# Softmax sums in four column tiles, inverses placed by ScalarE, masks cast by ScalarE, and a new order

## The chip, the cores and the metric

The kernel runs on all 8 cores of one Trainium2 chip. Each core computes one batch element, and nothing is exchanged between the cores. The metric is the device time of the slowest core in microseconds (us).

## The reference, cut to what matters

Two blocks follow each other on x of shape (8, 1024, 128), all in fp32.

```python
# block 1: causal attention, 8 heads of 64, rotary positions
q, k, v = (heads(layernorm(x) @ W.T) for W in (Wq, Wk, Wv))
scores = einsum(rope(q), rope(k)) / sqrt(64)        # masked to keys <= query
attn = einsum(softmax(scores), v)
x = x + layernorm(concat(attn) @ Wo.T)
# block 2: nested experts, 8 heads of 16, full attention over 1024 keys
#   token quarter e uses the first 128 / 2**e columns of its normed input
q, k, v = xn[..., :m] @ w[:, :m].T + b              # per quarter
out_e = attn2[..., :m] @ o_w[:m, :m].T + o_b[:m]    # padded to 128
x = x + layernorm(concat(out_e) + layernorm(x))
```

## The kernel before, in words

**Tiling.** A core holds 1024 tokens with 128 features. They are treated in two halves c of 512 tokens. Block 1 runs in 8 steps n: step n is pair n % 4 of two heads for the queries of half n // 4. In a step, `rot` (L1000, L1425, L1269) projects and rotates q and k on TensorE, VectorE and GpSimd, `split` and `stack` cut them into a high and a low part and copy them by DMA into the layout of the next products, `max1` (L1012, L1452) takes a maximum of each query's scores, and `top1` turns the maxima into a row that is subtracted inside the score product. `unit1` (L922, L1115) is one block of 128 keys by up to 512 queries for one head: scores on TensorE with the causal mask added by one more product (L940), then the exponential on ScalarE into the tile `probs`. `pv1` (L944) multiplies the exponentials with the values; for that TensorE is used as two column tiles of 64, one for each head (in the profile's rows `128*64`).

**The softmax sums.** GpSimd adds the exponentials of a step over key blocks into `acc` (L1240), 128 partitions by 512 queries for each head. When that is done, `sum1` (L1032) multiplies `acc` with 64 columns of ones, so that each of the two heads fills 64 partitions of one PSUM bank with its sums, each sum repeated 64 times. `recip` (L1463) inverts the bank on VectorE in two instructions of 128 partitions by 256 queries and writes into `ot`; `scale` (L1474) multiplies the attention output by it. `ot` is the input of `oproj` (L1039), the product with Wo for a half. The tile `ot` holds the q and k weights before that, so `recip` also waits until those have been split, and in the second half until `oproj` of the first is done.

**Masks.** A causal mask is added in two products. In `unit1` keys lie on the partitions, and the product is identr (an identity in fp32r) with a window of kmask, 128 columns of mask between zeros. In `max1` queries lie on the partitions, and the product is identr with a window of qmask, the transposed mask. The step `masks` (L1494) makes identr, kmask and qmask on VectorE out of two tiles that DMAs have brought, in four operations.

**Block 2** has 8 blocks (a, b, g): query half a, key half b, group g of four heads. `proj2` and `v2p` project, SyncE copies into `qs` and `ks`, `max2` and `top2` give the maxima, `unit2` scores and exponentials, `pv2` (L969) the product with the values in four column tiles of 32, one for each head (`128*32` in the rows); `oev`, `o2T`, `wts` join the two key halves, `aoT`, `fproj` and the last layernorm finish.

**The order.** Nothing of the order is written by hand. `list_schedule` (L459) is a planner: each item has a path over the engines (P TensorE, A ScalarE, V VectorE, G GpSimd, S SyncE's DMA queue), an assumed time for each (`TIME`, `time_of`), what it needs (`needs`), and a priority, the assumed length of what is behind it plus an offset by group (`PULL`). The planner plays the run through with these numbers and lays down a fixed order for each engine, and which of the 6 PSUM banks (`ring`) each item takes. The engines then run those orders strictly, and wait for each other by semaphores. So every assumed time or offset that is changed can move any item on any engine. In the order before, `masks` stands on VectorE behind the first two rotation products and ahead of the low part of y0T for the second half; GpSimd's order has the rotation's sums (L1280) and the low parts of the weights (`wsplit`, L1267) alternating, the one of Wv among them.

The lines that follow are those that the change touches, with what calls them.

## Time and profile before

| | us |
|---|---|
| median of 3 runs (lowest, highest) | 336.41 (335.49, 336.88) |
| the profiled execution's own time | 336.91 |
| its span, first to last instruction, slowest core (core 6) | 334.1 |
| spans of the eight cores | 330.8 to 334.1 |
| TensorE busy in the span | 294.1 |
| VectorE busy | 235.2 |
| ScalarE busy | 155.9 |
| GpSimd busy | 154.6 |

The time of an execution is some 3 us more than the span of its instructions. A busy share is that of the span; a busy TensorE is not TensorE at its peak, since matmuls are pipelined and fp32 products take two instructions each. PEld is the loading of weights, beside PE. The granted clock is the share of TensorE's full clock of 2.4 GHz that the chip lets through: 1.00 is full, 0.50 is 1.2 GHz. Cores differ little, and all show a mean clock from 0.942 to 0.967.

### The profile page before, as it was taken

To read this page: it belongs to the slowest core of one execution; us is meant where nothing else is said; L and a number is where in the kernel's file an instruction comes from. 1 tells how busy PE (TensorE), PEld (TensorE's weight loads), DVE (VectorE), ACT (ScalarE), POOL (GpSimd) and SP (SyncE) were. 2 spreads that over 40 slices of the span, in tenths; PEclk is the share of its full clock that TensorE was granted. 3 is DMA by queue.
4 is the path that set the end of the run, shared out by engine and by line. 5 is a ranking of instruction groups with operands and counts; after the bars stand their busy time and mean duration, and the time that the engine had idled before them with its cause. 6 is when DMAs were issued, how large, how long until landed. Compare 5 with 4: busy or idle time off the path is not lost.

```text
span 334.1 us, 6676 instructions; the slowest of 8 cores (330.8 to 334.1 us)
## 1 busy us (share of the span) xinstructions
PE 294.1 (88%) x1602; PEld 187.7 (56%) x1602; DVE 235.2 (70%) x426; ACT 155.9 (47%) x307; POOL 154.6 (46%) x219
## 2 busy tenths in 40 slices
PE   4639999989999999989899987888999999999950
PEld 4538887758686775755565462553444545454340
DVE  5474797768999689759466746957778879764153
ACT  2324333421353036353352355546576675776912
POOL 7774449547467779999979933100000000000014
PEclk9996999999999999999999999959999999999995
DMA  5936778440610072413200022043200000000002
GB/s 127 283 82 159 174 171 207 116 94 2 144 49 1 14 177 64 105 25 73 57 0 3 4 72 57 8 97 89 64 2 2 4 0 1 3 2 3 0 0 63
DMA packets 15259, 21.68 MB, mean 65 GB/s; under 512 B 3244, under 2 KB 6764, under 8 KB 15224
## 3 DMA queue, kind: packets, MB, share of 16 engines
q1 hardware_dynamic: 15224, 21.27, 26.6%
q8 instruction: 15, 0.25, 0.3%
q14 instruction: 20, 0.16, 0.2%
HBM read 3.81 MB, written 0.52 MB: 13 GB/s over the span
## 4 chain that ended last, share of the span: by engine, by line
PE 62%; DVE 9%; issue 8%; SPq 7%; POOL 6%; DMA 4%; ACT 3%; DVEq 0%; POOLq 0%; ACTq 0%
PE ring L966 9%; PE ring L1073 8%; PE attn L982 8%; SPq L850 6%; PE ring L1010 6%; PE attn L956 5%; PE ring L1022 5%; PE ring L936 4%; PE ring L937 3%; PE ring L1044 2%; DMA x<-x_dram 2%; PE ring L999 2%; PE ring L1055 2%; PE ring L1026 2%; POOL probs L1262 2%
## 5 line engine op out<-in xcount | busy, mean ns | idle before, releaser
L1132 ACT ACTIVATE probs<-ring 128x512 f32<-128x512 f32 (+1 forms) x208 | 107.6, 589 | 75.6 <-PE ring L966 26.5
L1513 DVE TENSOR_REDUCE mx<-ring 128x1 fp32r<-128x512 f32 x128 | 79.7, 682 | 29.1 <-PE ring L1073 28.9
L1262 POOL TENSOR_TENSOR probs<-probs 128x256 f32<-128x256 f32 (+2 forms) x64 | 58.2, 925 | 12.9 <-ACT probs L1132 9.6
L1301 POOL TENSOR_SCALAR var<-moments 128x4 f32<-128x4 f32 x10 | 2.3, 234 | 127.5 <-DVE moments L1397 127.1
L1458 DVE TENSOR_REDUCE mx<-ring 128x1 f32<-128x512 f32 x64 | 33.6, 579 | 6.2 <-PE ring L1022 6.1
L1280 POOL TENSOR_TENSOR rqk<-rtmp 128x256 f32<-128x256 f32 x32 | 26.0, 821 | 22.8 <-DVE rtmp L1435 20.6
L982 PE MATMUL attn<-probs,v 128*32 128x512 f32 x256 | 34.1, 604 | 2.3 <-ACT probs L1132 2.3
L956 PE MATMUL attn<-probs,v 128*64 128x512 f32 (+3 forms) x192 | 34.9, 495 | 0.0
L1473 DVE RECIPROCAL ot<-ring 128x256 f32<-128x256 f32 x16 | 27.3, 1735 | 7.5 <-PE ring L1037 7.4
L1435 DVE TENSOR_TENSOR rtmp<-ring,rope 128x512 f32<-128x512 f32 x32 | 21.8, 686 | 11.0 <-PE ring L1010 9.8
L936 PE MATMUL ring<-steps,k 128*128 128x512 f32 (+2 forms) x64 | 23.7, 370 | 0.1
L1010 PE MATMUL ring<-y0t,qs 128*128 128x256 f32 x64 | 19.9, 311 | 3.5 <-DVE qs L1445 2.1
L937 PE MATMUL ring<-steps,k 128*128 128x512 f32 (+2 forms) x64 | 22.9, 358 | 0.0
L1022 PE MATMUL ring<-k,steps 128*128 128x512 f32 (+2 forms) x64 | 22.8, 374 | 0.0
L1142 ACT CAST hilo<-rqk 128x512 fp32r<-128x512 f32 x16 | 9.9, 619 | 25.7 <-POOL rqk L1280 18.4
L956 PEld LDWEIGHTS attn<-probs,v 128*64 128x64 f32 x192 | 12.1, 136 | 15.4 <-issue 13.3
L1255 POOL TENSOR_TENSOR probs<-probs 128x384 f32<-128x384 f32 (+1 forms) x16 | 18.7, 1175 | 0.9 <-ACT probs L1132 0.5
L1010 PE MATMUL ring<-y0t,wqk_lo 128*128 128x256 f32 x64 | 19.0, 296 | 0.0
L1010 PE MATMUL ring<-qs 128*128 128x256 f32 x64 | 18.9, 295 | 0.0
L1451 DVE TENSOR_TENSOR hilo<-rqk,hilo 128x512 fp32r<-128x512 f32 x16 | 14.9, 930 | 4.5 <-ACT hilo L1142 4.3
L940 PE MATMUL ring<-kmask,identr 128*128 128x256 f32 x64 | 17.9, 280 | 0.0
L1026 PE MATMUL ring<-qmask,identr 128*128 128x256 f32 x64 | 17.4, 280 | 0.0
(133 smaller groups left out, 545.9 us busy)
## 6 DMA issues: line engine op xcount, KB each, us to landing
steps<-hilo SPq DMA_DIRECT2D x24, 256.0 KB, 3.4
steps<-hilo SPq DMA_DIRECT2D x24, 128.0 KB, 3.4
k<-hilo SPq DMA_DIRECT2D x8, 256.0 KB, 3.8
steps<-hilo SPq DMA_DIRECT2D x32, 64.0 KB, 2.0
rope<-rope_in_dram SPq DMA_DIRECT2D x2, 512.0 KB, 8.9
k<-hilo SPq DMA_DIRECT2D x8, 128.0 KB, 3.4
k<-hilo SPq DMA_DIRECT2D x16, 64.0 KB, 2.0
qs<-hilo SPq DMA_DIRECT2D x16, 64.0 KB, 2.0
```

Source lines behind the costliest of these rows:

```text
L936: mm(d, kx[:, 0, key], q[:, 0, m0:], start=True, stop=False)
L937: last = mm(d, kx[:, 1, key], q[:, 1, m0:], start=False, stop=True)
L956: last = mm(O[n % 2][D1 * h:D1 * h + D1, q0:], v1[:, kb, (2 * p + h) * D1:(2 * p + h + 1) * D1], probs[:, SLOT_OF[u], c0:c0 + HALF - q0], ...
L966: mm(s[:, :], ks[b][:, 4 * g + h, kb * P:(kb + 1) * P], qs[a][:, 4 * g + h, :], start=True, stop=True).then_inc(s_ready, 1)
L982: last = mm(O[g][32 * h:32 * h + 32, :], v2[:, HT * b + kb, 4 * g + h, :], probs[:, SLOT_OF[u], :], start=(kb == 0), stop=(kb == HT - 1), ...
L1010: last = mm(m[:, part * HALF // 2:(part + 1) * HALF // 2], ws[:, p, "qk".index(w), part, :], y[:, t0:t0 + HALF // 2], start=(k3 == 0), sto ...
L1022: last = mm(m[:, 0:multiplied], qq[:, n % NQ, h, 0, qb * P:(qb + 1) * P], keys(n, h, b)[:, 0, 0:multiplied], start=True, stop=True)
L1132: nc.scalar.activation(probs[:, SLOT_OF[u], c0:c1], bank_of(item)[:, c0:c1], ACT.Exp, scale=SCALE1 if item[0] == "unit1" else SCALE2).then ...
L1262: add(a[:, q0:], a[:, q0:], probs[:, SLOT_OF[u], c0:c0 + HALF - q0], ALU.add).then_inc(sum_done, 1)
L1458: last = V.tensor_reduce(dst, m[:, 0:w], AX_X, ALU.max)
L1473: last = V.reciprocal(ot[:, pair_of(n), cols], bank_of(("sum1", n))[:, cols])
L1513: last = V.tensor_reduce(mx2[:, a, b, HT * h + qb:HT * h + qb + 1], m[:, :], AX_X, ALU.max)
```

## The change

- `sum1` uses TensorE as four column tiles of 32 instead of two of 64. Each tile takes one head and 256 of the 512 queries, so the sums of a step fill 128 partitions by 256 columns: partitions 0 to 31 hold head 0 and queries 0 to 255, 32 to 63 head 0 and queries 256 to 511, 64 to 127 head 1 in the same way.
- `recip` is one instruction of 128x256 for each step, into a new tile `over_sums` with two slots; it no longer touches `ot`. It waits for the spreads of the step before last.
- `spread` is new: per step and head, four copies on ScalarE (32 partitions by 256 columns) from `over_sums` to their places in `ot`, 64 copies in all. The wait for `ot` to be free moves there. `scale` waits for both spreads of its step.
- `masks` moves to ScalarE and has two casts: the identity into the middle of `ipad` (a tile of 384 columns with zeros on both sides, in place of qmask) and kmask. The mask in `max1` is now kmask's block as weights times a window of `ipad`; the count and shape of the products stay.
- The q/k cast of `split` waits for both rotation quarters, the planner's needs get two entries that were implied, many assumed times are changed, and every offset in `PULL` and the planner's three constants are new: a new order on all engines and new banks.

```diff
 def divide(n):
-    return [("sum1", n), ("recip", n, 0), ("recip", n, 1), ("scale", n)]
+    return [("sum1", n), ("recip", n), ("spread", n, 0), ("spread", n, 1), ("scale", n)]
...
-    "pv1": "P", "pv2": "P", "sum1": "P", "recip": "V", "scale": "V", "stats": "VG", "norm": "A",
+    "pv1": "P", "pv2": "P", "sum1": "P", "recip": "V", "spread": "A", "scale": "V", "stats": "VG", "norm": "A",
...
-    "masks": "V", "consts": "G", "blank": "G", "mark1": "S",
+    "masks": "A", "consts": "G", "blank": "G", "mark1": "S",
...
-    "split": (0.53, 0.65), "stack": (2.75,), "unit2": (0.23, 0.49), "pv2": (0.9,), "sum1": (0.95,),
-    "recip": (1.72,), "scale": (0.61,), "oproj": (3.6,), "x1": (0.61,),
+    "split": (0.53, 0.65), "stack": (2.75,), "unit2": (0.23, 0.49), "pv2": (0.9,), "sum1": (0.5,),
+    "recip": (1.7,), "spread": (1.1,), "scale": (0.61,), "oproj": (3.6,), "x1": (0.8,),
...
-SLACK, RESERVED, STAY = 0.91, 0, 484.1
+SLACK, RESERVED, STAY = 1.52, 0, 478.9
...
-        qmask = sb("qmask", [P, 3 * P], F32R)
-        identr = sb("identr", [P, P], F32R)
+        ipad = sb("ipad", [P, 3 * P], F32R)
+        identr = ipad[:, P:2 * P]
...
+        over_sums = sb("over_sums", [P, 2, HALF // 2])
...
                     if b == c:
                         at = multiplied - w
-                        last = mm(m[:, multiplied - 2 * P:multiplied], identr[:], qmask[:, at:at + 2 * P],
+                        last = mm(m[:, multiplied - 2 * P:multiplied], kmask[:, P:2 * P], ipad[:, at:at + 2 * P],
                                   start=False, stop=True, skip_group_check=True)
...
                     for h in range(2):
-                        last = mm(m[D1 * h:D1 * h + D1, :], ones[:], acc[:, n % 2, h, :], start=True, stop=True,
-                                  skip_group_check=True)
+                        for x in range(2):
+                            row = 2 * D2 * (2 * h + x)
+                            last = mm(m[row:row + 2 * D2, 0:HALF // 2], ones[:, 0:2 * D2],
+                                      acc[:, n % 2, h, HALF // 2 * x:HALF // 2 * (x + 1)], start=True, stop=True,
+                                      skip_group_check=True)
...
+                if k == "masks":
+                    act.wait_ge(mask_loaded, 16)
+                    act.wait_ge(ident_loaded, 16)
+                    act.wait_ge(masks_zeroed, 2)
+                    nc.scalar.copy(identr, ident[:])
+                    nc.scalar.copy(kmask[:, P:2 * P], mask32[:]).then_inc(evac_done, 1)
+                    return
...
+                if k == "spread":
+                    _, n, h = item
+                    act.wait_ge(vec_done, after("vec_done", ("recip", n)))
+                    if half_of(n):
+
+                        act.wait_ge(m_ready, after("m_ready", ("oproj", 0)))
+                    else:
+                        act.wait_ge(vec_done, after("vec_done", WSPLITS[0]))
+                        act.wait_ge(low_done, after_all("low_done", WSPLITS[1:PAIRS]))
+                    for x in range(2):
+                        row = 2 * D2 * (2 * h + x)
+                        for r in range(2):
+                            to = D1 * h + 2 * D2 * r
+                            last = nc.scalar.copy(ot[to:to + 2 * D2, pair_of(n), HALF // 2 * x:HALF // 2 * (x + 1)],
+                                                  over_sums[row:row + 2 * D2, n % 2, :])
+                    last.then_inc(evac_done, 1)
+                    return
...
                 if k == "recip":
-                    _, n, x = item
-                    cols = slice(HALF // 2 * x, HALF // 2 * (x + 1))
+                    n = item[1]
                     dve.wait_ge(m_ready, after("m_ready", ("sum1", n)))
-                    if half_of(n):
-
-                        dve.wait_ge(m_ready, after("m_ready", ("oproj", 0)))
-                    else:
-                        dve.wait_ge(vec_done, after("vec_done", WSPLITS[0]))
-                        dve.wait_ge(low_done, after_all("low_done", WSPLITS[1:PAIRS]))
-                    last = V.reciprocal(ot[:, pair_of(n), cols], bank_of(("sum1", n))[:, cols])
+                    if n >= 2:
+                        dve.wait_ge(evac_done, after("evac_done", ("spread", n - 2, 1)))
+                    last = V.reciprocal(over_sums[:, n % 2, :], bank_of(("sum1", n))[:, 0:HALF // 2])
                 if k == "scale":
                     n = item[1]
+                    dve.wait_ge(evac_done, after_all("evac_done", [("spread", n, x) for x in range(2)]))
                     dve.wait_ge(pv_done, after("pv_done", ("pv1", n, len(GROUPS1[half_of(n)]) - 1)))
...
-                if k == "masks":
-                    dve.wait_ge(mask_loaded, 16)
-                    dve.wait_ge(ident_loaded, 16)
-                    dve.wait_ge(masks_zeroed, 2)
-                    V.tensor_copy(identr[:], ident[:])
-                    V.tensor_copy(kmask[:, P:2 * P], mask32[:]).then_inc(link, 1)
-                    ch.wait()
-                    V.tensor_scalar(mask32[:], mask32[:], -1.0, MASKED, ALU.mult, ALU.add).then_inc(link, 1)
-                    ch.wait()
-                    last = V.scalar_tensor_tensor(out=qmask[:, P:2 * P], in0=ident[:], scalar=-MASKED, in1=mask32[:],
-                                                  op0=ALU.mult, op1=ALU.add)
```

## Rows read from the trace of the kernel before

**Rows 1.** The page's part 1: busy us, share of the span, instructions.

```profile
PE 294.1 (88%) x1602; PEld 187.7 (56%) x1602; DVE 235.2 (70%) x426; ACT 155.9 (47%) x307; POOL 154.6 (46%) x219
```

**Rows 2.** Stretches: length, busy us of PE, PEld, DVE, ACT, POOL, granted clock, DMA.

```profile
18.90:24.40 5.50, 0.14 (x2) 0.00 (x0) 4.59 (x7) 0.44 (x1) 3.33 (x4) 0.94 0.17 36
24.40:30.40 6.00, 5.96 (x19) 5.13 (x20) 1.67 (x2) 2.20 (x4) 3.68 (x4) 0.50 0.81 185
...
40.00:200.00 160.00, 153.58 (x893) 105.92 (x891) 122.29 (x203) 61.96 (x124) 119.67 (x161) 1.00 0.32 74
200.00:235.00 35.00, 28.61 (x122) 15.39 (x122) 24.73 (x47) 19.84 (x39) 4.94 (x11) 0.90 0.27 65
235.00:320.00 85.00, 83.63 (x444) 40.81 (x443) 59.57 (x107) 57.65 (x116) 0.00 (x0) 1.00 0.03 6
```

**Rows 3.** Timeline, TensorE, 18.6 to 25: start us, us, engine, line, operation, idle before.

```profile
24.44 0.77 PE L999 MATMUL ring<-qs,y0t 128*128 128x512 f32 x1 [5.39 <-POOL wv_lo L1267]
```

**Rows 4.** Timeline, GpSimd, 16 to 25.

```profile
18.59 1.27 POOL L1267 TENSOR_TENSOR wqk_lo<-ot,qs 128x512 fp32r<-128x512 f32 x1
22.03 1.04 POOL L1280 TENSOR_TENSOR rqk<-rtmp 128x256 f32<-128x256 f32 x1 [2.17 <-DVE rtmp L1435]
23.03 1.26 POOL L1267 TENSOR_TENSOR wv_lo<-probs,qs 128x512 fp32r<-128x512 f32 x1
```

**Rows 5.** Timeline, VectorE, 16 to 25.

```profile
17.17 0.85 DVE L1498 CAST identr<-ident 128x128 fp32r<-128x128 f32 x1 [0.31 <-DVE rtmp L1435]
...
20.53 0.69 DVE L1445 TENSOR_TENSOR qs<-ring,y0t 128x512 fp32r<-128x512 f32 x1 [0.17 <-DVE qmask L1503]
21.20 0.69 DVE L1435 TENSOR_TENSOR rtmp<-ring,rope 128x512 f32<-128x512 f32 x1
```

**Rows 6.** Timeline, ScalarE, 17 to 26.

```profile
17.45 0.58 ACT L1224 CAST y0t<-ring 128x512 fp32r<-128x512 f32 x1
...
25.07 0.62 ACT L1142 CAST hilo<-rqk 128x512 fp32r<-128x512 f32 x1 [5.72 <-POOL rqk L1280]
```

**Rows 7.** Stretches within 200 to 235, same columns.

```profile
217.00:225.00 8.00, 6.63 (x18) 4.08 (x18) 4.70 (x9) 3.66 (x7) 0.00 (x0) 0.58 0.39 94
```

**Rows 8.** Groups by form, TensorE: count, busy us, mean ns, idle us before.

```profile
L956 PE MATMUL attn<-probs,v 128*64 128x512 f32 x96 | 23.7, 604 | 0.0
...
L1037 PE MATMUL ring<-probs,ones 128*64 128x512 f32 x32 | 8.4, 603 | 1.7 <-POOL probs L1262 1.7
...
L956 PE MATMUL attn<-probs,v 128*64 128x256 f32 x32 | 5.0, 392 | 0.0
```

**Rows 9.** Timeline, TensorE, 180 to 194.

```profile
181.04 1.03 PE L1037 MATMUL ring<-probs,ones 128*64 128x512 f32 x4
182.00 0.39 PE L1077 MATMUL ring<-ident,mx 128*16 128x128 f32 x2
...
193.78 0.46 PE L1044 MATMUL ring<-wo_sb,ot 128*128 128x128 f32 x2
```

**Rows 10.** Timeline, TensorE, 264.6 to 266.5.

```profile
264.75 0.40 PE L1073 MATMUL ring<-k,steps 128*128 128x512 f32 x1
265.07 1.07 PE L982 MATMUL attn<-probs,v 128*32 128x512 f32 x8
```

**Rows 11.** Groups by form, VectorE.

```profile
L1473 DVE RECIPROCAL ot<-ring 128x256 f32<-128x256 f32 x16 | 27.3, 1735 | 7.5 <-PE ring L1037 7.4 <-DVE m L1462 0.2
```

**Rows 12.** Waits of TensorE: for whom, us in total, times, longest.

```profile
PE ring L1010 <- DVE m L1458: 1.3, 3, 0.5
```

**Rows 13.** Groups by form, ScalarE.

```profile
L1132 ACT ACTIVATE probs<-ring 128x512 f32<-128x512 f32 x176 | 93.5, 607 | 57.7 <-PE ring L966 26.5 <-PE ring L937 16.9 <-PE ring L940 13.3
L1132 ACT ACTIVATE probs<-ring 128x384 f32<-128x384 f32 x32 | 14.9, 490 | 17.8 <-PE ring L940 13.1 <-POOL probs L1262 4.6
```

**Rows 14.** Timeline, VectorE, 181 to 194.

```profile
188.19 3.37 DVE L1473 RECIPROCAL ot<-ring 128x256 f32<-128x256 f32 x2 [1.71 <-PE ring L1037]
191.73 0.69 DVE L1478 TENSOR_TENSOR ot<-attn,ot 128x512 f32<-128x512 f32 x1 [0.17 <-DVE ot L1473]
```

More of the change, by code:

```diff
@@ L190 @@
 ROT_AT = {i: k for k, i in enumerate(ROTS)}
-RECIPS = [[("recip", n, x) for x in range(2)] for n in range(STEPS)]
 TOPS2 = [i for i in MAX2 if i[0] == "top2"]
@@ L214 @@
 LANDED = {
-    (("stats", "x", 0), "V"): 4.9, (("stats", "x", 1), "V"): 7.9, (("y0T", 0), "P"): 6.0, (("wsplit", 0), "A"): 7.4,
-    (("wsplit", 1), "A"): 13.2, (("wsplit", 4), "A"): 13.9, (("masks",), "V"): 14.1, (("rot", 0, "k", 0), "V"): 11.2,
+    (("stats", "x", 0), "V"): 5.2, (("stats", "x", 1), "V"): 8.5, (("y0T", 0), "P"): 6.0, (("wsplit", 0), "A"): 7.8,
+    (("wsplit", 1), "A"): 13.6, (("wsplit", 4), "A"): 14.3, (("masks",), "A"): 15.0, (("rot", 0, "k", 0), "V"): 11.2,
     (("rot", PAIRS, "k", 0), "V"): 20.0, (("xnT", 0), "A"): 20.0,
@@ L245, in time_of @@
     if k == "stats":
-        return 1.4 if engine == "V" else 2.3 if item[1] == "y" else 1.75
+        return 1.35 if engine == "V" else 3.0 if item[1] == "y" else 2.0
     if k == "wsplit" and item[1]:
@@ L249, in time_of @@
     if k == "norm":
-        return 0.8 if engine == "A" else 1.05
+        return 0.8 if engine == "A" else 1.4
     if k == "normp":
-        return 0.75
+        return 0.88
     if k == "o2T" and engine == "V":
-        return 1.8 if item[3] else 0.36
+        return 1.95 if item[3] else 0.4
     if k == "unit1":
@@ L258, in time_of @@
         own = sum(2 * (HALF - m0) / columns + MASK1 * (kb >= HT * half_of(item[1])) for kb, _, _, m0 in groups)
-        return {"P": own, "A": 0.06 + (c1 - c0) / 1200, "G": 0.95 if len(groups) == 2 else 1.24}[engine]
+        return {"P": own, "A": 0.06 + (c1 - c0) / 1200, "G": 1.25}[engine]
     if k == "pv1":
@@ L340, in needs @@
             out[first].append((SLOTTED[s - 1], path_of(SLOTTED[s - 1])[0]))
-    if k == "recip" and item[2]:
-        out["V"].append((RECIPS[item[1]][0], "V"))
     if k == "stack":
@@ L354, in needs @@
             if item[1] == 0:
-                out["P"].append((("masks",), "V"))
+                out["P"].append((("masks",), "A"))
         if k == "max2":
             _, a, b, h, _ = item
-            out["P"] += [(("proj2", a, "q", h // 4), "S"), (("proj2", b, "k", h // 4), "S")]
+            out["P"] += [(("proj2", a, "q", h // 4), "S"), (("proj2", b, "k", h // 4), "S"), (("clear", "k", b), "S")]
         if k == "top1" and item[1] >= 2:
@@ L404, in needs @@
         n = item[1]
-        out["V"] += [(("sum1", n), "P"), (("oproj", 0), "P") if half_of(n) else last(WSPLITS[PAIRS - 1])]
+        out["V"].append((("sum1", n), "P"))
+        if n >= 2:
+            out["V"].append((("spread", n - 2, 1), "A"))
+    if k == "spread":
+        n = item[1]
+        out["A"] += [(("recip", n), "V"), (("oproj", 0), "P") if half_of(n) else last(WSPLITS[PAIRS - 1])]
+        if not half_of(n):
+            out["A"].append(last(WSPLITS[0]))
     if k == "scale":
         n = item[1]
-        out["V"] += [(i, "V") for i in RECIPS[n]] + [(("pv1", n, len(GROUPS1[half_of(n)]) - 1), "P")]
+        out["V"] += [(("spread", n, x), "A") for x in range(2)] + [(("pv1", n, len(GROUPS1[half_of(n)]) - 1), "P")]
     if k == "oev":
@@ L534 @@
 PE_JOBS = ACT_FREES + DVE_FREES
-ACT_DOES = tuple(k for k in ACT_FREES if k != "oproj") + ("y0T", "wsplit", "split", "oev", "wts", "norm", "resid")
+ACT_DOES = tuple(k for k in ACT_FREES if k != "oproj") + ("y0T", "wsplit", "split", "oev", "wts", "norm", "resid", "masks", "spread")
 POOL_TILES = ("normp", "resid")
-DVE_DOES = tuple(k for k in DVE_FREES if k != "sum1") + ("stats", "split", "recip", "scale", "x1", "proj2", "wts", "add", "masks")
+DVE_DOES = tuple(k for k in DVE_FREES if k != "sum1") + ("stats", "split", "recip", "scale", "x1", "proj2", "wts", "add")
 DVE_FREE_RUNNING = ("recip", "max1", "max2", "rot", "split", "proj2", "top1")
-LINKS = {"stats": 1, "wts": 1, "masks": 2}
+LINKS = {"stats": 1, "wts": 1}
 def increments(item):
@@ L916, in free_bank @@
                     elif old[0] == "sum1":
[L917 removed]
+                        pe.wait_ge(vec_done, after("vec_done", ("recip", old[1])))
                     else:
@@ L939, in unit1 @@
                         at = c0 - (q0 - m0)
-                        last = mm(s[:, at:at + 2 * P], identr[:], kmask[:, P - (q0 - m0):3 * P - (q0 - m0)],
+                        last = mm(s[:, at:at + 2 * P], identr, kmask[:, P - (q0 - m0):3 * P - (q0 - m0)],
                                   start=False, stop=True, skip_group_check=True)
@@ L1015, in job @@
                     if n == 0:
-                        pe.wait_ge(vec_done, after("vec_done", ("masks",)))
+                        pe.wait_ge(evac_done, after("evac_done", ("masks",)))
                     if (h, qb, b) == (0, 0, 0):
@@ L1138, in split @@
                 k = SLOT_AT[item]
-                act.wait_ge(rope_done, after("rope_done", ("rot", n, w, 1)))
+                act.wait_ge(rope_done, after_all("rope_done", [("rot", n, w, x) for x in range(2)]))
                 if k >= 2:
```

18 lines of the change are left out of this document (10 added, 8 removed), and 54 rows, old and new, of the table PULL.

## The prediction

> **What bounds the kernel now.** I read the page's busy shares first: TensorE is busy for 294.1 us of the 334.1 us span, VectorE for 235.2, ScalarE for 155.9, GpSimd for 154.6 [rows 1]. A high busy share of TensorE alone can hide waits, so the table of stretches came next [rows 2]. It splits the run into four parts. From 40 to 200 us (first attention) TensorE is busy 153.58 of 160 us at full granted clock, so only 6.4 us of idle are there to be won, and work taken off TensorE there shortens the run nearly one for one. From 200 to 235 us, where the second half's projections and their copies are waited for, it is busy 28.61 of 35 us. From 235 to 320 us (second attention) it is busy 83.63 of 85 us; the change has no operation there. And at the start, from 18.9 to 24.4 us, it does almost nothing (0.14 us), and after that it runs six microseconds at a granted clock of 0.50, that is 1.2 GHz instead of 2.4.
>
> The timelines show why the start is empty. TensorE waits 5.39 us for wv_lo on GpSimd [rows 3]. GpSimd had been free since 18.59 + 1.27 = 19.86 us, but the next operation of its fixed order, the rotation's sum, waited 2.17 us for VectorE, and only behind that sum stands wv_lo, from 23.03 to 24.29 us [rows 4]. VectorE in turn was late with that product (21.20 us) because it did the four mask operations from 17.17 us on, up to the start of y0T's low part at 20.53 us [rows 5].
>
> The terms below are made against the profiled execution, 336.91 us (its span of 334.1 and 2.8 around it). The median of the three timed runs is 336.41, so 0.5 is taken off at the end.
>
> **Masks off VectorE (start).** What goes: identr, kmask and two operations for qmask, 20.53 - 17.17 = 3.36 us of VectorE [rows 5]. What comes: two 128x128 casts on ScalarE, which is idle for 5.72 us before 25.07 us [rows 6], so they are hidden; without that cover they would hold up a cast by twice some 0.25 us (607 - 3 x 117 ns, by the exponentials below). The low part of y0T needs ScalarE's cast, done at 17.45 + 0.58 = 18.03 us [rows 6], so it runs from about 18.2 to 18.9, the product to 19.6, and GpSimd is itself busy up to 19.86. It then needs 1.04 + 1.26 us for the sum and wv_lo: 22.2 instead of 24.3 us. Gain 2.1 to 2.3 us; I take 2.2. Bounds: 0, if the new order puts something else ahead of wv_lo, and 5.4, if it puts wv_lo ahead of the sum.
>
> **The clock behind it.** The gap of 5.4 us shrinks to about 3.2. The work from 24.4 to 30.4 us ran at 0.50, so at full clock it would take 3.0 us less [rows 2]. Whether a gap of 3.2 us is still followed by the low clock no row decides: 5.4 us was. The half-clock stretch at 217 to 225 us (0.58) came while TensorE was busy 6.63 of 8 us [rows 7], so idle time alone is not the whole of it. I take 1.0 out of 0 to 3.0, also because VectorE and GpSimd then have to keep up with a faster TensorE.
>
> **The sums.** Per pair step (8 in all) the sum was one product for each of two heads, 64 columns of the array by 512 queries, each in two instructions (32 records, 8.4 us busy) [rows 8]. From the start of one to the start of what follows it takes 182.00 - 181.04 = 0.96 us [rows 9]. Now there are four products of 32 columns by 256 queries. If the four run side by side, each streams half as long. The nearest rows for that are the second product of attention, 604 ns at 512 queries and 392 ns at 256 [rows 8]: 0.212 us less per instruction, two behind each other in a tile, 0.42 us less per sum. That four tiles do run side by side is shown by eight instructions of 128*32 in 1.07 us [rows 10], where four of 128*64 take 1.03 us [rows 9]. 8 x 0.42 = 3.4 us. Bounds: 0 (no overlap of four 256-query tiles) and 4.0.
>
> Against that stands the change of shape. After a 128x128 product the first 128*32 product starts 265.07 - 264.75 = 0.32 us later [rows 10], where 512 columns at 2.4 GHz are 0.21: 0.1 us for a change of shape. Before, a sum stood next to a 128*64 product without a change; now each such neighbour costs one, at most 8 to 16 of them: 0 to 1.6 us, I take 0.4. The Trainium skill, "TensorEngine Tiling (Array Packing)", Key Properties, says that changing the tiling mode drains the engine; by that rule the saving per sum would be smaller wherever a 64-column product is its neighbour, and the rows above with their 0.1 us agree with it for a change from the full array.
>
> **Reciprocals.** 16 of 1735 ns, 27.3 us, become 8 of the same shape: VectorE loses 13.9 us [rows 11]. TensorE hardly waits for VectorE here: the products of the rotation wait 1.3 us for a maximum [rows 12], and all its idle time from 40 to 200 us is 6.4 us. I take 0.5 out of 0 to 3. A bank that held a sum is also free one reciprocal earlier.
>
> **Spreading on ScalarE.** New: 8 steps x 8 copies of 32x256, 64 copies. An exponential costs 607 ns at 512 columns and 490 at 384 [rows 13], 117 ns per 128; so 256 columns are 0.23 us when copies follow without a gap and 607 - 2 x 117 = 373 ns alone. That is 15 to 24 us of ScalarE, in a stretch where it is busy 61.96 of 160 us [rows 2]: 98 us are free, which is the cover. The spread stands ahead of exponentials in ScalarE's fixed order, four copies (0.9 to 1.5 us) at a time, and VectorE's scale now waits for all eight, with the maxima queued behind it. The chain from reciprocal to scale is 191.73 - 188.19 = 3.54 us before [rows 14]; after, 1.75 + (1.9 to 3.0) + two hand-overs of 0.2 = 4.0 to 5.1 us, less the 0.42 that the sum ends earlier. At the end of the stage the product with Wo starts at 193.78 us [rows 9], 1.36 us after the scale ends at 192.42, so a delay of up to 1.2 us is covered. I take 0.7 us of loss for exponentials that come late, out of 0 to 17.6 (16 groups of four copies x 1.1 us).
>
> **The new order.** The priorities of the planner all change, and no row says in which way. In the last stretch there is little to win (1.4 us idle), from 200 to 235 us 6.4 us of idle and about 3.4 at the low clock (8 us at 0.58). I take 0, with 3 either way.
>
> **Sum.** 2.2 + 1.0 + 3.4 - 0.4 + 0.5 - 0.7 = 6.0 us. 336.9 - 6.0 = 330.9, by the median 330.4 us.
>
> **The rivals.**
> Rival 1, the gap goes with its clock: the order also puts the second half's projection earlier, the low clock is gone at the start (another 2 us) and half of the idle time from 200 to 235 us (3 us). 330.4 - 5 = 325.4 us. For it: both holes lie on the path. Against: the chain in the second hole runs through copies and statistics that are not touched.
> Rival 2, the start gives nothing: GpSimd's queue ends the wait anyway or the new order spends it. Only the sums stay, with their losses: 3.4 - 0.4 + 0.5 - 0.7 = 2.8, that is 333.6, and up to 335.5 if the order loses 2 us more.
> Rival 3, slower: ScalarE's spreads hold up exponentials from 40 to 200 us. Exponentials feed both the second product and the release of banks, so TensorE stands when one is late. If two thirds of the 17.6 us are exposed, the cost is 11.7 in place of 0.7: 341.4 us. It decides from 6.7 of 17.6 us, about four in ten of the groups. Against it: ScalarE is idle six tenths of that stretch; for it: TensorE idles only 4% there, so it has no slack of its own.
> Rival 4, the four tiles don't run side by side at 256 queries: a sum costs as much as before, 3.4 us are missing: 333.8 us.
>
> **How the numbers follow.** Forecast 0.49 (its own range 327.5 to 333), rival 1 0.13, rival 2 0.20, rival 3 0.11, rival 4 0.07. A measurement here tells about 0.5% from no change, so faster is below 334.7 and slower above 338.1. Faster: 0.49 + 0.13 + 0.08 of rival 2 + 0.06 of rival 4 = 0.76; within 0.5%: 0.12 + 0.01 = 0.13; slower 0.11. For 8 in 10 the range leaves out rival 3 and half of rival 1: 325.5 to 336.0.
>
> **What would show it.** Four-tile sums: the products of the sum at about 0.55 us per step, 4.5 us busy in all. Start: no masks on VectorE, TensorE's longest wait for wv_lo near 3 us. Reciprocals: 8, near 14 us. Spreads: 64 copies, 15 to 24 us, with TensorE's idle time from 40 to 200 us not above 8 us; if it is above 13, rival 3 holds. The prediction is wrong if the gap at the start stays at 5 us, if a sum still takes 1 us, or if the hole from 200 to 235 us grows by more than 3 us.

## The result, and the profile after

The changed kernel takes 341.65 us (median; lowest 340.64), the kernel before, run beside it on the same chip, 336.64. The ratio is 1.0144, with a 95% interval of 1.0126 to 1.0163: slower by 5.0 us, where 6.0 less was forecast. In this and every later pair some executions ran with a lower clock on one die; ratios leave them out. The profiled execution has a span of 340.1 us (334.1 before).

The page's busy shares of the kernel after, to be read beside [rows 1]:

```profile
PE 298.7 (88%) x1634; PEld 192.1 (56%) x1634; DVE 218.7 (64%) x414; ACT 180.8 (53%) x373; POOL 155.4 (46%) x219
```

VectorE lost 16.5 us and ScalarE gained 24.9; both are what the edit asked for. TensorE is busy 4.6 us longer although its sums got shorter. A matmul at the low clock counts as longer busy (0.63 us for 512 columns where 0.39 is usual, shown below), so this already points at the clock. The stretches of the kernel after, columns as in [rows 2]:

```profile
18.90:24.40 5.50, 3.26 (x13) 2.76 (x14) 2.26 (x3) 2.04 (x4) 5.28 (x5) 0.67 0.52 116
24.40:30.40 6.00, 6.00 (x31) 5.36 (x30) 3.19 (x6) 2.41 (x5) 2.11 (x3) 0.74 0.54 125
...
40.00:200.00 160.00, 147.60 (x880) 104.34 (x879) 105.99 (x183) 82.44 (x178) 118.55 (x156) 0.96 0.31 74
137.00:150.00 13.00, 8.37 (x41) 6.10 (x38) 9.85 (x19) 5.90 (x15) 11.94 (x26) 0.75 0.50 118
188.00:203.00 15.00, 11.49 (x55) 8.46 (x54) 10.45 (x17) 3.22 (x8) 7.30 (x16) 0.77 0.09 20
200.00:235.00 35.00, 31.42 (x140) 16.81 (x139) 20.34 (x47) 21.32 (x42) 5.48 (x13) 0.93 0.14 33
```

The start improved as forecast: 3.26 us of work where there was 0.14, then a clock of 0.74 instead of 0.50. From 40 to 200 us the idle time of TensorE doubled, from 6.4 to 12.4 us, and the clock fell from 1.00 to 0.96. Most of it lies in two holes, at 137 to 150 us and at 188 to 203 us. Rival 1 expected a gain behind that, from the stretch of 200 to 235 us. The table below shows none, as the way from the last product with Wo to the last `pv2` is 1.6 us longer.

Milestones of the two profiled executions give the account (times of single instructions in the traces, us):

| | before | after | difference |
|---|---|---|---|
| first product of V starts | 24.4 | 21.7 | -2.7 |
| from there to the end of the last product with Wo | 172.9 | 180.6 | +7.7 |
| from there to the start of the last `pv2` | 119.6 | 121.2 | +1.6 |
| from there to the end | 17.2 | 16.6 | -0.6 |
| span | 334.1 | 340.1 | +6.0 |

So the loss is in the first attention and at its end. The groups of the kernel after for the new operations (columns: line, engine, operation, count, busy us, mean ns, idle us before and what ended it):

```profile
L1199 ACT COPY ot<-over_sums 32x256 f32<-32x256 f32 x64 | 25.7, 402 | 8.7 <-DVE over_sums L1500 5.7 <-PE ring L1052 2.2
L1500 DVE RECIPROCAL over_sums<-ring 128x256 f32<-128x256 f32 x8 | 14.0, 1752 | 4.8 <-PE ring L1044 4.8
L1506 DVE TENSOR_TENSOR ot<-attn,ot 128x512 f32<-128x512 f32 x8 | 5.5, 692 | 10.4 <-ACT ot L1199 9.9 <-DVE m L1490 0.2 <-DVE mx L1490 0.2
L1044 PE MATMUL ring<-probs,ones 128*32 128x256 f32 x64 | 5.4, 390 | 0.8 <-POOL probs L1294 0.8
```

L1199 is the spread, L1500 the reciprocal, L1506 the scale, L1044 the sum. VectorE stands idle for 9.9 us in front of its scales, waiting for ScalarE's copies. Before, that wait was a hand-over of 0.17 us on VectorE itself [rows 14].

### The profile page after: what moved, and what is told of

Same layout as the page of the kernel before. It is cut to its first block, busy times and chain, and to the rows that moved or that the text cites. A ratio compares the mean times of both kernels' runs of the same rounds, so it can differ in the third digit from the quotient of the medians.

```text
span 340.1 us, 6813 instructions; the slowest of 8 cores (335.8 to 340.1 us)
## 1 busy us (share of the span) xinstructions
PE 298.7 (88%) x1634; PEld 192.1 (56%) x1634; DVE 218.7 (64%) x414; ACT 180.8 (53%) x373; POOL 155.4 (46%) x219
## 3 DMA queue, kind: packets, MB, share of 16 engines
HBM read 3.81 MB, written 0.52 MB: 13 GB/s over the span
## 4 chain that ended last, share of the span: by engine, by line
PE 72%; DMA 6%; issue 5%; DVE 4%; SPq 4%; ACT 4%; POOL 2%; ACTq 0%; POOLq 0%; DVEq 0%
PE ring L971 10%; PE attn L961 9%; PE ring L1081 9%; PE attn L987 9%; PE ring L1027 5%; PE ring L941 5%; PE ring L1015 5%; PE ring L942 4%; DMA ot<-wqk_dram 3%; DMA steps<-hilo 3%; PE ring L1052 3%; PE ring L1031 2%; PE ring L908 2%; PE ring L1004 2%; PE ring L945 2%
## 5 line engine op out<-in xcount | busy, mean ns | idle before, releaser
L1294 POOL TENSOR_TENSOR probs<-probs 128x256 f32<-128x256 f32 (+2 forms) x64 | 60.3, 961 | 10.2 <-ACT probs L1140 7.4
L987 PE MATMUL attn<-probs,v 128*32 128x512 f32 x256 | 34.8, 618 | 0.5 <-ACT probs L1140 0.4
L1312 POOL TENSOR_TENSOR rqk<-rtmp 128x256 f32<-128x256 f32 x32 | 25.3, 801 | 21.1 <-DVE rtmp L1467 19.7
L1467 DVE TENSOR_TENSOR rtmp<-ring,rope 128x512 f32<-128x512 f32 x32 | 21.7, 685 | 15.6 <-PE ring L1015 13.7
L1199 ACT COPY ot<-over_sums 32x256 f32<-32x256 f32 x64 | 25.7, 402 | 8.7 <-DVE over_sums L1500 5.7
L1027 PE MATMUL ring<-k,steps 128*128 128x512 f32 (+2 forms) x64 | 23.7, 385 | 4.5 <-DMA steps<-hilo 4.4
L941 PE MATMUL ring<-steps,k 128*128 128x512 f32 (+2 forms) x64 | 24.4, 381 | 0.9 <-DVE rtmp L1467 0.8
L942 PE MATMUL ring<-steps,k 128*128 128x512 f32 (+2 forms) x64 | 23.2, 363 | 0.0
L1015 PE MATMUL ring<-qs 128*128 128x256 f32 x64 | 19.3, 302 | 0.0
L1031 PE MATMUL ring<-ipad,kmask 128*128 128x256 f32 x64 | 18.1, 288 | 0.0
L945 PE MATMUL ring<-kmask,ipad 128*128 128x256 f32 x64 | 17.9, 280 | 0.0
L1500 DVE RECIPROCAL over_sums<-ring 128x256 f32<-128x256 f32 x8 | 14.0, 1752 | 4.8 <-PE ring L1044 4.8
```

Of the source, the lines that this page charges most:

```text
L941: mm(d, kx[:, 0, key], q[:, 0, m0:], start=True, stop=False)
L942: last = mm(d, kx[:, 1, key], q[:, 1, m0:], start=False, stop=True)
L987: last = mm(O[g][32 * h:32 * h + 32, :], v2[:, HT * b + kb, 4 * g + h, :], probs[:, SLOT_OF[u], :], start=(kb == 0), stop=(kb == HT - 1), ...
L1015: last = mm(m[:, part * HALF // 2:(part + 1) * HALF // 2], ws[:, p, "qk".index(w), part, :], y[:, t0:t0 + HALF // 2], start=(k3 == 0), sto ...
L1027: last = mm(m[:, 0:multiplied], qq[:, n % NQ, h, 0, qb * P:(qb + 1) * P], keys(n, h, b)[:, 0, 0:multiplied], start=True, stop=True)
L1294: add(a[:, q0:], a[:, q0:], probs[:, SLOT_OF[u], c0:c0 + HALF - q0], ALU.add).then_inc(sum_done, 1)
```

## The two holes

TensorE's timeline of the kernel after, around the first hole:

```profile
139.86 0.64 PE L1044 MATMUL ring<-probs,ones 128*32 128x256 f32 x8 [0.83 <-POOL probs L1294]
...
144.68 0.77 PE L1027 MATMUL ring<-k,steps 128*128 128x512 f32 x1 [3.41 <-DMA steps<-hilo]
...
148.55 0.63 PE L1027 MATMUL ring<-k,steps 128*128 128x512 f32 x1
```

TensorE waits 3.41 us for the rotated q of the last pair, and then runs at the low clock, 0.63 us for a 512-column product against 0.39 before the wait, until 150.2 us. The chain that leads there, on GpSimd, VectorE and in SyncE's queue:

```profile
129.13 1.87 POOL L1312 TENSOR_TENSOR rqk<-rtmp 128x256 f32<-128x256 f32 x2
...
133.90 1.40 DVE L1483 TENSOR_TENSOR hilo<-rqk,hilo 128x512 fp32r<-128x512 f32 x1
```

GpSimd does the rotation's sum that this q needs only at 129.13 us, and VectorE, with maxima and statistics ahead in its order, the low part only at 133.90. Then eight copies are issued one after another, the first at 135.42 and the last at 140.81 us, and the last one lands 3.63 us later.

The second hole is the end of the last pair's chain, on TensorE, VectorE and ScalarE of the kernel after:

```profile
188.09 0.64 PE L1044 MATMUL ring<-probs,ones 128*32 128x256 f32 x8
188.66 1.20 PE L1081 MATMUL ring<-k,qs 128*128 128x512 f32 x4
...
191.86 2.80 PE L1081 MATMUL ring<-k,qs 128*128 128x512 f32 x5 [1.20 <-DVE over_sums L1500]
196.18 6.42 PE L1052 MATMUL ring<-wo_sb,ot 128*128 128x128 f32 x32 [1.52 <-DVE ot L1506]
...
187.91 1.28 DVE L1530 TENSOR_REDUCE mx<-ring 128x1 fp32r<-128x512 f32 x2
189.36 0.69 DVE L1526 TENSOR_TENSOR v<-ring,b2v_bc 128x512 f32<-128x512 f32 x1 [0.17 <-DVE mx L1530]
189.97 1.75 DVE L1500 RECIPROCAL over_sums<-ring 128x256 f32<-128x256 f32 x1
191.63 3.01 DVE L1530 TENSOR_REDUCE mx<-ring 128x1 fp32r<-128x512 f32 x5
195.34 0.69 DVE L1506 TENSOR_TENSOR ot<-attn,ot 128x512 f32<-128x512 f32 x1 [0.70 <-ACT ot L1199]
...
191.86 3.31 ACT L1199 COPY ot<-over_sums 32x256 f32<-32x256 f32 x8 [4.73 <-DVE over_sums L1500]
```

The sum starts at 188.09, the reciprocal only at 189.97 (two maxima and an add stand ahead of it in VectorE's order), the eight copies take 3.31 us, the scale starts at 195.34 and the product with Wo at 196.18: 8.1 us from sum to product. Beside the copies TensorE has five products to do (2.80 us), then it waits 1.52 us, and the 32 products with Wo take 6.42 us at a granted clock of 0.57. The same place in the kernel before, where the last sum is the one at 186.94 us (the sum in [rows 9] is that of the pair before it):

```profile
186.94 1.08 PE L1037 MATMUL ring<-probs,ones 128*64 128x512 f32 x4 [0.63 <-POOL probs L1262]
...
193.78 3.81 PE L1044 MATMUL ring<-wo_sb,ot 128*128 128x128 f32 x32
```

From sum to product it was 6.8 us there, only 1.3 less. But TensorE had other products to do all the way, and the 32 products then took 3.81 us at full clock. So more is lost by the missing work beside the chain, with the low clock behind it, than by the chain's length.

Both holes also stand in `after_one_copy`, the changed kernel with a quarter of ScalarE's copies (its run is reported below):

```profile
140.86 0.76 PE L1027 MATMUL ring<-k,steps 128*128 128x512 f32 x1 [3.14 <-DMA steps<-hilo]
...
187.49 2.80 PE L1081 MATMUL ring<-k,qs 128*128 128x512 f32 x5 [1.17 <-DVE over_sums L1500]
191.35 6.76 PE L1052 MATMUL ring<-wo_sb,ot 128*128 128x128 f32 x32 [1.06 <-DVE ot L1506]
```

So the time that ScalarE spends on copies makes little of either. An estimate of what they cost there: waits of 3.14, 1.17 and 1.06 us, 5.1 us at a granted clock of 0.50 (2.6 lost), and 6.76 instead of 3.81 us for the product with Wo, 10.9 us together.

## The experiments

Each kernel was run against the kernel before on the same chip; times are medians. `order_old_sums` and `after_one_copy` are built on the kernel after. All others are built on the kernel before, with its planned order, its places in the banks and its assumed times, so that one edit at a time is put into an order held still.

### Each part in the old order, and the new order with the old sums

`m_only` moves the masks alone:

```diff
+ORDER["V"].remove(("masks",))
+ORDER["A"].insert(<the first item planned over 1 us after VectorE's masks>, ("masks",))
 (and the casts, ipad and waits of the change)
```

> The kernel before in its own order, with one part of the change: the masks are cast by ScalarE (two casts, between the cast of y0T and that of Wv), everything else as before. The changed kernel's trace has the wait for wv_lo at 2.24 us instead of 5.39. Theory A (the new order costs the time, the parts by themselves gain): 2 to 3 us faster than before, 333.7 to 334.7 us, with the wait for wv_lo near 2.5 us. Theory B (the spreads on ScalarE cost the time): the same, since it holds no spread. Theory C (the gain of the start is eaten further on by the wait at the second half's projections): same as before within 1 us.

Measured: 332.44 us, ratio 0.9883 [0.9865, 0.9901], 4.1 us faster, more than any of the three theories had. TensorE's wait for wv_lo is down to 3.34 us:

```profile
21.82 0.47 PE L1004 MATMUL ring<-qs,y0t 128*128 128x512 f32 x1 [3.34 <-POOL wv_lo L1279]
```

The stretch from 24.4 to 30.4 us has a granted clock of 0.86, and 0.50 before [rows 2].

`s_only` makes the four-tile sums, one reciprocal and the eight copies, in the old order, with the masks left on VectorE; `ms` does both:

```diff
+_v.remove(("recip", _n, 1))
+_v[_v.index(("recip", _n, 0))] = ("recip", _n)
+_a[_i:_i] = [("spread", _n, 0), ("spread", _n, 1)]   # when the reciprocal is planned to end
```

> The kernel before in its own order with the sums alone changed: four column tiles, one reciprocal, the 64 copies on ScalarE, each step's eight put where its reciprocal is planned to be done; masks on VectorE as before. Theory A (the new order costs the time): sums give 0.4 us a step, 3.2 us, and the spreads are mostly covered: 333 to 336 us. Theory B (spreads cost): 25.7 us of ScalarE stand in front of exponentials, and the scale of the last step is late ahead of the product with Wo: slower than before by 3 us or more, 339 to 343 us.

Measured: 359.71 us, ratio 1.0725 [1.0648, 1.0803]: theory B's direction, but more than three times its cost.

> Both parts of the change (masks on ScalarE, four-tile sums with spreads) in the order of the kernel before. It differs from the changed kernel in the order alone. Theory A (order): the sum of the two parts, 331 to 334 us, 8 to 10 us below the changed kernel. Theory B (spreads): 337 to 341 us, near the changed kernel.

Measured: 356.68 us, ratio 1.0595 [1.0569, 1.062], far above both theories. Against `m_only` the sums with their spreads cost 24.2 us. One step of `ms` shows how, on ScalarE, VectorE and TensorE:

```profile
60.02 3.31 ACT L1209 COPY ot<-over_sums 32x256 f32<-32x256 f32 x8
63.35 1.36 ACT L1150 ACTIVATE probs<-ring 128x512 f32<-128x512 f32 x3
...
63.49 0.69 DVE L1516 TENSOR_TENSOR ot<-attn,ot 128x512 f32<-128x512 f32 x1 [3.64 <-ACT ot L1209]
...
64.30 0.36 PE L1037 MATMUL ring<-k,steps 128*128 128x256 f32 x1 [2.04 <-ACT probs L1150]
64.49 0.28 PE L1041 MATMUL ring<-ipad,kmask 128*128 128x256 f32 x1
...
66.24 0.42 PE L1041 MATMUL ring<-ipad,kmask 128*128 128x256 f32 x1
```

Eight copies fill ScalarE for 3.31 us, the exponentials start behind them at 63.35, TensorE finds no free bank for 2.04 us, and from 65.9 us a 256-column product takes 0.42 us instead of 0.28. At the same time VectorE waits 3.64 us ahead of its scale, with the split and the maxima of the next pair behind it. Over the run VectorE's waits for the copies add up to 26.2 us (for whom, us in total, times, longest):

```profile
DVE ot L1516 <- ACT ot L1209: 26.2, 7, 4.5
```

TensorE waits 16.0 us in all for exponentials in `ms`.

`order_old_sums` is the other way round, the new order with masks on ScalarE, but the sums, two reciprocals and no spreads of the kernel before:

> The changed kernel in its new order, with its masks on ScalarE, but with the old sums: two tiles of 64 columns by 512 queries, two reciprocals straight into ot, no spreads. Theory A (order): it stays slow, 341 to 346 us, as the cheaper sums are gone and VectorE has 14 us more. Theory B (spreads): it comes back to 333 to 336 us.

Measured: 349.44 us, ratio 1.037 [1.0327, 1.0412], above theory A's range. With the masks on ScalarE throughout:

| | old order | new order |
|---|---|---|
| old sums | 332.44 | 349.44 |
| four-tile sums with spreads | 356.68 | 341.65 |

Neither row nor column is a plain sum: the new order costs 17.0 us with the old sums and wins 15.0 with the spreads. It was planned for one reciprocal and spreads, and was not planned again for two reciprocals, so what the order costs in itself this table does not say.

### What the sums win without the spreads

`four_tiles` adds to `m_only` the four products of 32 columns; both reciprocals stay and read the same 256 columns, and the inverses are not placed. `one_recip` leaves out the second reciprocal as well:

```diff
-V.reciprocal(ot[:, pair_of(n), cols], bank_of(("sum1", n))[:, cols])
+V.reciprocal(ot[:, pair_of(n), cols], bank_of(("sum1", n))[:, 0:HALF // 2])
 (one_recip:)
+ORDER["V"].remove(("recip", _n, 1))
```

> From m_only (332.4 us): the sums run as four column tiles of 32 by 256 queries, and the two reciprocals stay, both of 128x256, straight into ot. What it leaves out: the inverses are not put where they belong (both reciprocals read the same 256 columns). So this is the cheaper sum alone, with no copy on ScalarE and no reciprocal saved. Theory D (work taken off TensorE shortens the run one for one): the sum's 0.96 us becomes about 0.57 in the changed kernel's trace, 8 x 0.4 = 3 us: 329.4 us. Theory E (it goes into other waits, GpSimd's sums and the second half's chain): 331.5 to 332.5 us.

Measured: 329.76 us, ratio 0.9796 [0.9771, 0.9821]; 2.7 us less than `m_only`, as theory D had it.

> As four_tiles, with the second reciprocal of each step gone as well (8 instead of 16, 14 us of VectorE less); half of each step's inverses are left out. Theory D' (VectorE is not what TensorE waits for): within 1 us of four_tiles. Theory F (VectorE's 14 us were in the way of maxima and banks): 2 to 4 us faster than four_tiles. Either way it bounds what the change could have won with free spreading.

Measured: 330.38 us, ratio 0.9817 [0.978, 0.9854]. That is theory D': 14 us less on VectorE, and no gain. Its busy time from 40 to 200 us falls from 120.88 to 108.44 us, TensorE's stays.

```profile
40.00:200.00 160.00, 151.23 (x927) 104.27 (x926) 120.88 (x209) 64.56 (x128) 119.17 (x163) 1.00 0.31 72
```
```profile
40.00:200.00 160.00, 151.18 (x928) 104.21 (x927) 108.44 (x201) 64.61 (x128) 120.05 (x163) 1.00 0.31 72
```

The first row is of `four_tiles`, the second of `one_recip`.

### The hand-over against the copies

Both kernels keep the chain reciprocal, ScalarE, scale with all its waits, and do one copy of four in each spread (so the inverses of the other rows and columns are missing):

```diff
-for x in range(2):
+for x in range(1):
     row = 2 * D2 * (2 * h + x)
-    for r in range(2):
+    for r in range(1):
```

> The run ms (both parts in the order of the kernel before, 356.7 us) with one copy of four in each spread; three quarters of the inverses are left out. In ms VectorE waits 26.2 us for the spreads in scale, and exponentials stand behind eight copies of 3.3 us. Theory B: the loss of 24 us against m_only goes in proportion to the copies: 335 to 340 us. Theory G (not the copies' time, but the hand-over from VectorE to ScalarE and back, is the loss): above 345 us.

Measured: 335.84 us, ratio 0.9971 [0.9946, 0.9996]. So in the old order the hand-over with 16 copies costs 5.5 us (335.84 - 330.38) and the other 48 copies cost 20.8 (356.68 - 335.84), which is more than the 19.3 us that they last (48 x 402 ns). That is theory B. VectorE's waits for the copies fall with them, from 26.2 to 8.2 us, and TensorE's waits for exponentials from 16.0 to 4.1 us.

> The changed kernel in its own order with one copy of four in each spread: 16 copies of 32x256 on ScalarE instead of 64, all waits as they are. It leaves three quarters of the inverses out of place. Theory B (the spreads' time on ScalarE, in front of exponentials and ahead of scale, is the loss): 19 us less of ScalarE bring the run from 341.65 to 332 to 336 us. Theory A (order): 339 to 341 us. What of the loss stays is the order's.

Measured: 337.83 us, ratio 1.0031 [1.0007, 1.0055]. It lies between the two theories: in the new order the 48 copies cost 3.8 us. Most of that is lost early, as the first half's product with Wo starts at 117.3 us in the kernel after and at 114.2 here.

### Places adapted by hand

`ms_late` is `ms` with the scale moved 2 to 12 items later in VectorE's order and the two spreads of a pair set apart on ScalarE. `ms_late_one_copy` is the same with one copy of four.

```diff
+_s = min(WHEN[_c, "P"] - 1.0, _t + 6.0)      # _c: the item of TensorE that first needs the scale or its buffer
+_v.insert(<the first item planned after _s>, ("scale", _n))
+_i = <the first item planned after _t + _h * min(2.5, (_s - _t) / 2)>
+_a.insert(_i, ("spread", _n, _h))
```

> The run ms (both parts in the order of the kernel before, 356.7 us) with two moves by hand: scale stands 2 to 12 items later on VectorE instead of right behind its reciprocal, and each step's two spreads stand apart on ScalarE, with exponentials between them. All the work is the same and correct. Theory H (what costs 21 us in ms is where the copies stand: VectorE held for 26.2 us in scale and exponentials behind 3.3 us in one piece): 335 to 343 us. Theory I (it is the 25.7 us on ScalarE themselves): 350 us or more. The changed kernel, whose order was planned with the spreads, is at 341.65.

Measured: 344.21 us, ratio 1.0227 [1.02, 1.0255], 12.5 us less than `ms` and 1 us above theory H's range. VectorE's wait for the copies is nearly gone, one of 4.7 us instead of 26.2 in all.

> ms_late with one copy of four in each spread; three quarters of the inverses are left out of place. ms_one_copy took 335.8 us, one_recip (no spread at all) 330.4. If the 5.4 us between them are VectorE's stand in scale (the hand-over to ScalarE and back), they go with scale standing later: 330.5 to 332.5 us. If they come from elsewhere: 334 us or more.

Measured: 332.88 us, ratio 0.9896 [0.9864, 0.9929]. About 3 of the 5.4 us go with the scale standing later, as the first expectation had it: the hand-over is down to 2.5 us over `one_recip`. But 48 copies still cost 11.3 us, 0.6 us per microsecond of copying, with a single wait of 4.7 us left on VectorE. ScalarE's queue ahead of the exponentials is part of it: TensorE's waits for exponentials are 7.3 us in `ms_late` and 3.8 here. The rest was not traced to one place.

### Copies on VectorE, and Wv's low part earlier

`m_wv` is `m_only` with GpSimd doing Wv's low part ahead of the third sum of the rotation:

```diff
+ORDER["G"].remove(WSPLITS[-1])
+ORDER["G"].insert(ORDER["G"].index(("rot", 0, "q", 0)), WSPLITS[-1])
```

> m_only (332.4 us, correct) with one move on GpSimd: the low part of Wv stands ahead of the third rotation sum, so that it runs in GpSimd's idle time. TensorE's wait for wv_lo is 3.34 us in m_only; GpSimd would end it at 19.3 + 1.3 = 20.6 instead of 21.7 us. If the start's gain goes through to the end: 1 us faster or more, 330 to 331.5 us, with the low clock from 23 to 26 us shortened. If the rotation behind it is then late: 332 to 333 us.

Measured: 331.89 us, ratio 0.9852 [0.9827, 0.9877]. Its interval overlaps that of `m_only`, so the 0.55 us between them are not established, and neither expectation is decided; the wait for wv_lo went from 3.34 to 2.67 us. It is the lowest time of a kernel that does all of the work, 4.8 us under the kernel before and 9.8 under the changed one.

`v_spread` asks whether the trouble is ScalarE's. It has the masks and Wv as in `m_wv`, the four-tile sums and one reciprocal straight into ot, and places the inverses by six copies of 32x256 on VectorE right behind it:

```diff
+for h in range(2):
+    for r in range(2):
+        last = V.tensor_copy(o[D1 * h + 32 * r:D1 * h + 32 * r + 32, HALF // 2:],
+                             o[D1 * h + 32:D1 * h + 64, 0:HALF // 2])
+...
+for h in range(2):
+    last = V.tensor_copy(o[D1 * h + 32:D1 * h + 64, 0:HALF // 2], o[D1 * h:D1 * h + 32, 0:HALF // 2])
```

> m_wv (331.9 us) with the four-tile sums and one reciprocal, but spread by VectorE itself: the reciprocal writes 128x256 straight into ot, where two of the eight 32x256 parts already stand right, and six copies of 32x256 on VectorE follow in the place of the second reciprocal. Correct, nothing left out, nothing on ScalarE. VectorE's operations of 256 columns took 425 ns (the last of the o2T chain) and the reciprocal 1752: if a copy is 0.2 to 0.43 us, a step costs 2.95 to 4.3 us against 3.5 before, so VectorE's load is about the same. If the loss of the change is ScalarE's (theory B), the four tiles' gain of 2.7 us stays: 329 to 330.5 us. If the place of the copies doesn't matter (any engine's 8 small copies in the chain from sum to scale cost): 334 us or more.

Measured: a median of 356.53 us over seven executions (349.27 to 357.86), 337.48 for the kernel before beside it. They scatter too widely for a ratio, but even the lowest is 11.8 us above the median of before. Its copies by group:

```profile
L1497 DVE COPY ot<-ot 32x256 f32<-32x256 f32 x32 | 21.1, 660 | 0.9
L1502 DVE COPY ot<-ot 32x256 f32<-32x256 f32 x16 | 15.6, 972 | 0.9
```

36.7 us of copies on VectorE against 14 us of reciprocals saved. TensorE then waits for maxima and freed banks (4.9 us in one piece for a bank behind a reciprocal). So small copies on VectorE do not win the time back here. But their price is not one of copying alone. VectorE, GpSimd and again VectorE in the profiled execution, the lowest of the seven:

```profile
191.28 8.25 DVE L1502 COPY ot<-ot 32x256 f32<-32x256 f32 x2
191.56 7.53 POOL L1311 MEMSET steps<- 128x512 f32 x16
202.16 1.19 DVE L1497 COPY ot<-ot 32x256 f32<-32x256 f32 x4
```

One copy of the first two lasts 7.9 us and ends at 199.53, 0.4 us behind the last of GpSimd's sixteen memsets. The four at 202.16, with GpSimd idle, take 0.30 us each. The means of 660 and 972 ns hold both kinds (the median of the first group is 528 ns, of the second 292). So this run does not show that small copies cost the same on any engine: what they cost on VectorE with GpSimd idle beside them was not tried.

## Why the prediction was wrong

The steps, each with what the runs give for it:

| step | forecast | measured |
|---|---|---|
| masks off VectorE, with the clock behind the gap | 2.2 + 1.0 gain | 4.1 gain (`m_only`) |
| four-tile sums less change of shape | 3.4 - 0.4 gain | 2.7 gain (`four_tiles` over `m_only`) |
| half the reciprocals | 0.5 gain | 0.6 loss, within the scatter (`one_recip`) |
| spreads on ScalarE | 0.7 loss | 26.3 loss in the old order (5.5 + 20.8), 13.8 with adapted places (2.5 + 11.3); in the new order 3.8 for 48 of the 64 copies |
| new order | 0 | 7.5 loss together with the hand-over and 16 copies |

Two steps failed. The spreads were priced at 0.7 us, with ScalarE's idle time as their cover, and the new order, with the hand-over and the chain at the end of the stage, at nothing.

**Start: right.** The wait for wv_lo is 2.24 us in the kernel after (5.39 before, [rows 3]), V starts 2.7 us earlier, and the low clock behind it was worth more than the 1.0 us I took: the whole part brought 4.1 where 3.2 was forecast. ScalarE's casts took 0.29 us each and nobody waited for them.

**Sums: right.** TensorE's timeline has the eight instructions of a sum in 0.57 us from start to next (188.66 - 188.09), 0.96 before [rows 9]. 8 x 0.39 = 3.1 us with the changes of shape in it; 2.7 were measured. The tiles overlap: 256-column products of the whole array start 0.12 us apart at full clock (64.49 is followed by 64.61 in `ms`), so eight in a row would take 0.94 us by that estimate. Rival 4, no overlap, is out.

**Reciprocals: right in kind.** The prediction took 0.5 out of 0 to 3, because TensorE hardly waited for VectorE [rows 12].

**Spreads: this step failed, twice.** First the size. The prediction took 0.23 us per copy in a row, 373 ns alone, from the exponentials' 117 ns per 128 columns [rows 13]. A copy lasts 402 ns, and eight in a row take 3.31 us, 0.41 each: no overlap at all. Four exponentials, of 607 ns each [rows 13], do overlap, with 2.07 us for four. ScalarE's timeline of the kernel after:

```profile
236.96 2.07 ACT L1140 ACTIVATE probs<-ring 128x512 f32<-128x512 f32 x4 [0.48 <-PE ring L971]
```

That makes 25.7 us of copies in place of 15 to 24. The Trainium skill, "ScalarE: Activation LUTs", section "What ACT_TABLE_LOAD costs", gives 186 ns + 0.833 ns per column for an activation with immediate scale and bias, an estimate of 399 ns for 256 columns; the trace agrees with 402. It also has such instructions overlap by some 93 ns when back to back; for these copies the trace shows none. The size alone is not the error, as 25.7 us also fit into the 98 us that ScalarE was idle.

The error was to take those 98 us as cover. ScalarE works off a list written out beforehand. Eight copies in it are one block of 3.3 us, and whatever stands behind has to wait, however idle the engine is on average. The exponentials behind it free the banks of the first products, and TensorE has 6.4 us of idle time in that stretch, so it has nothing to absorb eight such blocks. In the old order this is what happens: TensorE waits 16.0 us for exponentials in `ms` and 4.1 with a quarter of the copies, and some of these waits are paid again at the low clock, as the one at 64.30 us. In the kernel after it is not. There TensorE's waits for exponentials are 2.3 us in all, against 2.6 in the kernel before, and this is the longest:

```profile
PE attn L961 <- ACT probs L1140: 1.0, 1, 1.0
```

So the term of 0.7 us was too small in both orders, but in the new one by 3.1 us for 48 of the 64 copies, not by 20.

**Rival 3: the right number by luck.** The prediction wrote down late exponentials as rival 3, with 11.7 us of cost and 341.4 us in all, and gave it 11 chances in 100, because "ScalarE is idle six tenths of that stretch" was read as an argument against it. The time measured is 341.65. But rival 3's mechanism is that of `ms`, 356.68 us, and not that of the kernel after, whose loss has two holes of another origin. Its sign was not met either: TensorE's idle time from 40 to 200 us is 12.4 us, above the 8 that the forecast allowed and below the 13 that rival 3 asked for.

**The chain at the end of the stage: also missed.** The prediction took a delay of up to 1.2 us there as covered, and from the start of the reciprocal to the scale 4.0 to 5.1 us. The runs show 5.4 us (189.97 to 195.34) and 1.3 before it, between the sum's end and the reciprocal, for VectorE's order (188.66 to 189.97). The product with Wo comes 1.3 us later behind its sum than before, and takes 2.6 us longer at the low clock (6.42 against 3.81). The prediction had no term for that clock.

**The new order: the 0 failed too.** Kernels with the hand-over and a quarter of the copies differ by their order and places, and one wait of `split`: 337.83 in the new order, 335.84 in the old one, 332.88 in the old one adapted by hand. So the new order is 2.0 to 5.0 us worse where the copies hardly weigh. With all copies it is the best of the three, 341.65 against 344.21 and 356.68, because it loses only 3.8 us to the 48 copies and the others 11.3 and 20.8. The account of the kernel after is then 336.6 - 4.1 - 2.7 + 0.6 = 330.4 without spreads; 3.8 for 48 copies; and 7.5 for the hand-over, 16 copies and the order together. So of the 11.3 us that separate this kernel from one without spreads the larger part is in what the prediction set at nothing or took as covered: the order with the hand-over and the chain at the end.

**What stays open.** How these 7.5 us divide between the hand-over and the order in the new order was not measured; 2.5 for the hand-over, from the adapted old order, is the nearest number. Nor which piece of the new order costs most: the first hole (3.41 us of wait and some 5 us at the low clock) comes from the last pair's q being late on GpSimd, VectorE and in the copies' queue, and the second from the last reciprocal standing behind two maxima and an add, with little other work for TensorE beside the chain. Both are read from the trace, and neither was repaired alone. Nor was the new order run with one reciprocal and no spreads, which would give its price without the hand-over.

## What to carry to other kernels

An engine's idle share is no cover for work put into a fixed order ahead of others' needs: count the block's length, what stands behind it, and how much slack its consumer has. Before a price goes to such work, split it into hand-over (one added engine in the chain) and occupancy, and hold the order still when testing it, for a new plan can both hide and add several microseconds. When a total agrees with a rival's number, look for the rival's own wait in the trace before believing it. Work that feeds few partitions isn't cheap: a saving of half the columns of one operation must pay for the instructions that put the result back.

## What the runs showed of the hardware

- A ScalarE copy from SBUF to SBUF of 32x256 lasts 402 ns, and eight in a row take 3.31 us, without overlap. The two mask casts of 128x128 on ScalarE last 0.29 us each and start 0.20 apart (16.80 and 17.00 us in the kernel after), so they do overlap. What makes the difference was not tested.
- A VectorE operation between tiles in SBUF can last several times as long while GpSimd works beside it. In `v_spread` a copy of 32x256 takes 0.30 us with GpSimd idle and once 7.9 us beside sixteen memsets. In the kernel before, a mask cast takes 0.85 us with GpSimd at work [rows 5], and the last mask operation, at 20.06 us, 0.29 us with GpSimd idle since 19.86.
- After a wait of only 2.04 us (`ms`, 64.30) TensorE ran 1.6 us at full clock and then went to half clock, with 256 columns in 0.42 us instead of 0.28; a wait of 3.41 us (after, 144.68) and one of 5.39 us [rows 3] were followed by it at once.
